# Choosing expert numbers on the vector engine alone, in 16-bit numbers, with cells of equal width in one operation

## The chip, the cores and the metric

The program runs on one core of a Trainium2 chip. A core has TensorE (PE: matrix products into PSUM), VectorE (DVE), ScalarE (ACT), GpSimd (POOL) and SyncE (SP), which run their own instruction streams and meet at semaphores, and DMA engines that move data. The metric is device time in microseconds (us), the median of several executions; durations within the program come from one execution that was profiled.

## The reference, cut to what matters

Two layers work on 2 x 1024 tokens of 128 numbers. The part in question is the product-key memory of the first layer. Each token has 8 heads; each head compares a query with two sets of 32 keys and keeps the best 8 of each. All sums of one from each set are scored, the best 8 pairs give 8 of 1024 experts, and the output mixes them:

```
sim = einsum('pbnhd,hkpd->pbnhk', q, keys)          # two sets of 32 keys
s, i = top_k(sim, 8); sx, sy = s[0], s[1]; ix, iy = i[0], i[1]
all_scores = sx[..., :, None] + sy[..., None, :]     # 8 x 8
all_idx = ix[..., :, None] * 32 + iy[..., None, :]
scores, pk = top_k(all_scores, 8)
idx = take_along_axis(all_idx, pk)
o = gelu(inputs . key_in[idx]) * softmax(scores)
out = sum(o * key_out[idx])
```

The second layer adds a linear recurrence with gates and a mixture of four experts with two chosen per token.

## The kernel before, in words

The program runs the first layer's state-space part first (lines up to about 720), and then one function, `memory_and_second_layer`, which holds everything here. It takes the 2048 tokens in four chunks (`STEPS`) of `CH` = 512, that is `TG` = 4 groups of 128 tokens on the partitions. The memory's choice of experts for chunk n is made one chunk ahead: `search(0)`, `select(0)` and `one_hots(0)` run ahead of the loop, and the loop's body `chunk(j, n)` with n = j + 1 handles the rest of chunk j and the choice for chunk n. The last chunk has no n.

On VectorE the order within a chunk is written out: `search(n)`, `normed(j)`, `select(n)`, `recur(j)`, `one_hots(n)`, `gate(j)`, `add_up(j)`.

- `search` finds the best 8 of each 32 similarities (L1083, L1090), and forms candidates. Since a pair (i, k) can be among the best 8 only if (i+1)(k+1) is at most 8, 20 cells are left (`NCELL`): for i = 0 to 7 the widths are 8, 4, 2, 2, 1, 1, 1, 1. For each i one addition writes scores (`cand`) and one writes expert numbers (`ecell`), for all 32 rows (`HG`, groups by heads) at once (L1099). Then the best 8 cells and their positions `pk` are found (L1106, L1111), `pk` is converted to floating point (L1114), and the largest score is subtracted (L1117) ahead of ScalarE's exponential.
- `positions`, on GpSimd, subtracts 0 to 19 from each position (L913): four operations of 64 x 20 elements a chunk, into two buffers.
- `select`, on VectorE, ends the softmax (L1123 to L1127) and then, for each group of tokens, has eight operations that test for zero and multiply by the expert numbers (L1133, 160 elements each), and one that sums over the 20 cells (L1137). The results are `esel`. TensorE transposes them (`turn`, L1341, L1344).
- `one_hots` turns expert numbers into one-hot rows and columns in 16-bit numbers (L1143 to L1172).
- On TensorE, `scatter` multiplies the one-hots (L1356), `mixed` forms the memory's output (L1367), and the rest are the second layer's products. `turn` stands behind three tiles of `hidden`.
- On GpSimd, `products` adds and multiplies ScalarE's evictions (L931, L940), `positions(j+1)` follows, then `hidden` (L922).
- `normed` (from L1179) adds the memory's output to the chunk and normalises it; it waits for L1367 (`o_mm`).

Names in the trace: `eq` and the intermediate expert numbers are views of `cw`, `esel` and (after the change) `pos` are views of `wp`, and `rb` and `cb` are views of `ecell`. Instructions of one engine meet at a semaphore only where a result of the engine's own is needed (`link`, `after`).

Of the kernel before, what the change touches and what calls it, by code (L numbers as in the profile page):

```python
# [719 lines left out]
H, NK, KD, TOPK = 8, 32, 128, 8  # L720
NE = NK * NK
TG = CH // P
STEPS = T // CH
PAIRS = TG // 2
RR, CC = P, NE // P
HG = TG * H

CELLS = [(i, TOPK // (i + 1)) for i in range(TOPK)]
NCELL = sum(n for _, n in CELLS)
SLOTS = 16  # L730
BANKS = P // SLOTS
WPARTS = 2
# [19 lines left out]
def memory_and_second_layer(nc, io, t, m):  # L752
# [5 lines left out]
    with ExitStack() as ctx:  # L758
        def sb(name, shape, dt=F32):
            return ctx.enter_context(nc.sbuf_tensor(name, shape, dt))  # L760

        def sem(name):
            return ctx.enter_context(nc.semaphore(name))
# [12 lines left out]
        cand = sb("cand", [P, HG, NCELL])  # L776
        ecell = sb("ecell", [P, HG, NCELL])
        sc8 = sb("sc8", [P, HG, TOPK])
        pk = sb("pk", [P, HG, TOPK], U32)
        pkf = pk[:].bitcast(F32)  # L780
        wsm = sc8
        zr = sb("zr", [P, HG])
        iota_c = sb("iota_c", [P, NCELL])
# [8 lines left out]
        cone = cw[:, :, WPARTS - 1]  # L792
        eq = cw[:].rearrange("p t a c -> p (t a c)").bitcast(F32)[:, 0:2 * H * TOPK * NCELL].rearrange(
            "p (b r c) -> p b r c", b=2, c=NCELL)
        ei, ri, ci = (eq[:, 0].bitcast(U32).rearrange("p r c -> p (r c)")[:, n * PAIRS * P:(n + 1) * PAIRS * P] for n in range(3))
        esel = wp[:, 0].rearrange("p t x -> p (t x)").bitcast(F32)
        rb, cb = (ecell[:].rearrange("p r c -> p (r c)").bitcast(F16)[:, n * PAIRS * P * 2:(n + 1) * PAIRS * P * 2].rearrange(
            "p (t x) -> p t x", x=2) for n in range(2))
# [52 lines left out]
        const_ok, xb_ok, sim_ok, top_ok, sc_ok, ex_ok = (sem(n) for n in ("const_ok", "xb_ok", "sim_ok", "top_ok", "sc_ok", "ex_ok"))  # L851
        pkf_ok, eq_ok, eqr_ok, tr_ok, ei_ok, hi_ok = (
            sem(n) for n in ("pkf_ok", "eq_ok", "eqr_ok", "tr2_ok", "ei_ok", "hi_ok"))
        hot_ok, s_mm, p_ok, o_mm, step_ok = (sem(n) for n in ("hot_ok", "s_mm", "p_ok", "o_mm", "pk_step"))
# [13 lines left out]
        with nc.Block() as block:  # L868
# [28 lines left out]
            def _(pool):  # L897
                nc.gpsimd.iota(iota_c[:], pattern=[[1, NCELL]], base=0, channel_multiplier=0,
                               allow_small_or_imprecise_dtypes=True).then_inc(const_ok, 1)
                nc.gpsimd.iota(iota_e[:], pattern=[[1, XE]], base=0, channel_multiplier=0,  # L900
# [3 lines left out]
                               allow_small_or_imprecise_dtypes=True).then_inc(const_ok, 1)  # L904

                def positions(n):

                    for g in range(TG):
                        pool.wait_ge(pkf_ok, n + 1)
                        if g >= 2:  # L910
                            pool.wait_ge(eqr_ok, TG * n + g - 1)
                        rows = pkf.rearrange("p r k -> p (r k)")[:, g * H * TOPK:(g + 1) * H * TOPK]
                        nc.gpsimd.tensor_tensor(eq[:, g % 2], rows[:, :, None].to_broadcast([P, H * TOPK, NCELL]),  # L913
                                                iota_c[:, None, :].to_broadcast([P, H * TOPK, NCELL]),
                                                ALU.subtract).then_inc(eq_ok, 1)

# [24 lines left out]

                positions(0)
                with pool.Fori(0, STEPS - 1) as j:
                    products(j)
                    positions(j + 1)
                    hidden(j)
# [100 lines left out]
            def _(dve):  # L1047
# [20 lines left out]
                def search(n, made):  # L1068
# [27 lines left out]
                    lo = 0  # L1096
                    for i, w in CELLS:
                        for dst, src in ((cand, s8), (ecell, f8)):
                            last = nc.vector.tensor_tensor(dst[:, :, lo:lo + w], src[0][:, :, i:i + 1].to_broadcast([P, HG, w]),  # L1099
                                                           src[1][:, :, 0:w], ALU.add)  # L1100
                        lo += w
                    link(last)
# [10 lines left out]
                    after()  # L1113
                    nc.vector.tensor_copy(pkf, pk[:]).then_inc(pkf_ok, 1)  # L1114
                    link(nc.vector.tensor_copy(zr[:], sc8[:, :, 0]))
# [3 lines left out]
                def select(n, made):  # L1119

                    link, after = links(n, step_ok, PER, made)
                    dve.wait_ge(ex_ok, n + 1)
                    link(nc.vector.tensor_reduce(zr[:], wsm[:], AX.X, ALU.add))  # L1123
                    after()
                    link(nc.vector.reciprocal(zr[:], zr[:]))
                    after()
                    link(nc.vector.tensor_tensor(wsm[:], wsm[:], zr[:, :, None].to_broadcast([P, HG, TOPK]), ALU.mult))  # L1127
                    for g in range(TG):
                        dve.wait_ge(eq_ok, TG * n + g + 1)
                        for h in range(H):  # L1130
                            found = eq[:, g % 2, h * TOPK:(h + 1) * TOPK]
                            cells = ecell[:, g * H + h, None, :].to_broadcast([P, TOPK, NCELL])
# [171 lines left out]
                nc.vector.tensor_scalar(ko[:], ko[:], 1.0 / WSCALE, None, ALU.mult).then_inc(ko_ok, 1)  # L1304
                dve.wait_ge(const_ok, 4)
                first = [0, 0]
# [13 lines left out]
            def _(pe):  # L1320
# [251 lines left out]
```

## Time and profile before

| | |
|---|---|
| median of 3 runs | 1163.68 us (1163.17 to 1168.18) |
| the profiled execution | 1162.9 us, its span 1161.1 us |
| busy, PE / DVE / ACT / POOL | 872.7 / 875.1 / 645.3 / 582.9 us |
| L913 (GpSimd, subtractions) | 38.6 us in 16 instructions |
| L1133 (VectorE, test and multiply) | 96 in the stretch from 600 us on: 36.5 us |

The span runs from the first instruction to the last. The engines work side by side, so busy times don't add up to the span: what counts in each stage is which engine the others wait for. The profile gives each instruction its start and its duration; on VectorE the next instruction can start shortly before the end shown for the one before.

### The profile page before, as it was taken

To read this page: it belongs to the slowest core of one execution; us is meant where nothing else is said; L and a number is where in the kernel's file an instruction comes from. 1 tells how busy PE (TensorE), PEld (TensorE's weight loads), DVE (VectorE), ACT (ScalarE), POOL (GpSimd) and SP (SyncE) were. 2 spreads that over 40 slices of the span, in tenths; PEclk is the share of its full clock that TensorE was granted. 3 is DMA by queue.
4 is the path that set the end of the run, shared out by engine and by line. 5 is a ranking of instruction groups with operands and counts; after the bars stand their busy time and mean duration, and the time that the engine had idled before them with its cause. 6 is when DMAs were issued, how large, how long until landed. Compare 5 with 4: busy or idle time off the path is not lost.

```text
span 1161.1 us, 14839 instructions
## 1 busy us (share of the span) xinstructions
PE 872.7 (75%) x4736; PEld 511.3 (44%) x4736; DVE 875.1 (75%) x2288; ACT 645.3 (56%) x1122; POOL 582.9 (50%) x379
## 2 busy tenths in 40 slices
PE   3767549889888898746113699958898588975998
PEld 2323234444444444443003446645366444665465
DVE  5676368999999999555999989589894998911201
ACT  4367779999999999442212273333633246322532
POOL 0011138999999999500205435473453736534233
PEclk9878859999999999976657789977999779996799
DMA  2151143143342512016000000000000000000000
GB/s 80 38 147 75 75 127 91 55 110 109 79 128 58 133 40 56 1 53 237 1 0 2 1 0 1 1 20 0 0 0 20 1 0 0 0 20 1 1 1 10
DMA packets 21995, 51.42 MB, mean 44 GB/s; under 512 B 3902, under 2 KB 10977, under 8 KB 21545
## 3 DMA queue, kind: packets, MB, share of 16 engines
q1 hardware_dynamic: 21929, 50.66, 14.9%
q8 instruction: 27, 0.44, 0.2%
q14 instruction: 39, 0.32, 0.1%
HBM read 39.90 MB, written 10.75 MB: 44 GB/s over the span
## 4 chain that ended last, share of the span: by engine, by line
DVE 25%; PE 22%; issue 3%; ACT 3%; POOL 2%; DMA 0%; DVEq 0%; ACTq 0%; SPq 0%; POOLq 0%
DVE rone L1161 6%; PE hps L1376 4%; DVE i L1090 4%; PE sps L1376 3%; PE sim L1393 3%; PE yps L1393 3%; DVE cw L1172 2%; DVE s L1083 2%; DVE pk L1111 2%; DVE ecell L1099 1%; PE sps L1334 1%; DVE cand L1099 1%; DVE cw L1133 1%; POOL sm L931 1%; POOL gg L940 1%
## 5 line engine op out<-in xcount | busy, mean ns | idle before, releaser
L625 POOL TENSOR_TENSOR hc<-hst,cb 128x1024 f32<-128x1024 f32 x128 | 299.9, 2372 | 52.1 <-DVE hst L587 50.8
L587 DVE TENSOR_TENSOR_SCAN hst<-dA,dbx 128x1024 f32<-128x1024 f32 x128 | 286.2, 2274 | 9.1 <-issue 5.6
L922 POOL TENSOR_TENSOR hid<-hid,h 128x512 f32<-128x512 f32 x88 | 134.9, 1542 | 151.4 <-ACT h L993 151.4
L558 ACT ACTIVATE prod<-uT,BT 128x256 f32<-128x256 f32 x442 | 188.3, 494 | 4.1 <-PE dbx L507 3.6
L507 PEld LDWEIGHTS dbx<-ident,prod 128*128 128x128 f32 x1024 | 112.5, 143 | 147.8 <-DVE hst L587 90.8
L507 PE MATMUL dbx<-ident,prod 128*128 128x128 f32 x1024 | 142.1, 283 | 41.3 <-DVE hst L587 27.3
L569 ACT ACTIVATE dA<-dtr,Au 128x1024 f32<-128x1024 f32 x128 | 145.3, 1136 | 1.4 <-DVE hst L587 1.3
L531 PE MATMUL yps<-hc,red 128*64 128x512 f32 x512 | 137.7, 617 | 3.4 <-POOL hc L625 3.4
L969 ACT ACTIVATE ev<-sps 128x512 f32<-128x512 f32 x64 | 37.8, 597 | 123.0 <-PE sps L1356 86.0
L1161 DVE TENSOR_TENSOR rone<-ecell,iota_r 128x2048 f16<-128x2048 f16 x64 | 98.7, 1618 | 0.0
L931 POOL TENSOR_TENSOR sm<-ev 128x256 f32<-128x256 f32 x64 | 46.7, 731 | 100.2 <-ACT ev L969 92.4
L913 POOL TENSOR_TENSOR cw<-pk,iota_c 128x1280 f32<-128x1280 f32 x16 | 38.6, 2425 | 108.8 <-DVE pk L1114 70.3
L1376 PE MATMUL sps<-x2T,w 128*128 128x512 f32 x176 | 84.6, 604 | 8.6 <-ACT h L993 8.6
L1376 PE MATMUL hps<-x2T,w 128*128 128x512 f32 x176 | 85.7, 610 | 2.5 <-ACT gg L961 2.1
L1356 PE MATMUL sps<-cw,rone 128*128 128x32 f16 x1024 | 48.0, 213 | 43.5 <-ACT ev L969 21.4
L190 POOL TENSOR_TENSOR u_t<-dt_t,xc 128x1024 f32<-128x1024 f32 x6 | 16.7, 2798 | 111.0 <-DVE dt_t L347 111.0
L992 ACT ACTIVATE hid<-sps 128x512 f32<-128x512 f32 x44 | 26.3, 599 | 82.6 <-PE sps L1376 77.3
L1356 PEld LDWEIGHTS sps<-cw,rone 128*128 128x128 f16 x1024 | 42.7, 111 | 54.4 <-ACT ev L969 25.9
L1367 PE MATMUL yps<-ko,gg 128*128 128x128 f32 x256 | 36.9, 317 | 24.6 <-POOL gg L940 24.6
L1376 PEld LDWEIGHTS sps<-x2T,w 128*128 128x128 f32 x176 | 32.7, 192 | 50.4 <-issue 29.4
L1376 PEld LDWEIGHTS hps<-x2T,w 128*128 128x128 f32 x176 | 33.5, 194 | 47.8 <-issue 32.9
L1262 DVE SCALAR_TENSOR_TENSOR xc<-yps,xw,xc 128x128 f32<-128x128 f32 x32 | 9.0, 344 | 58.0 <-PE yps L1393 57.6
(236 smaller groups left out, 1570.7 us busy)
## 6 DMA issues: line engine op xcount, KB each, us to landing
cb<-scr_c SPq DMA_DIRECT2D x64, 256.0 KB, 4.0
dtr<-scr_dt SPq DMA_DIRECT2D x32, 256.0 KB, 5.8
scr_xc<-xc SPq DMA_DIRECT2D x8, 512.0 KB, 3.1
scr_dt<-dt_t SPq DMA_DIRECT2D x8, 512.0 KB, 4.4
xch<-scr_xc SPq DMA_DIRECT2D x8, 512.0 KB, 4.9
w<-w_dram SPq DMA_DIRECT2D x1, 2816.0 KB
w<-w_dram SPq DMA_DIRECT2D x1, 1408.0 KB
scr_x<-x SPq DMA_DIRECT2D x2, 512.0 KB, 3.2
```

The costliest lines, as they stand in the source:

```text
L507: last = nc.tensor.transpose(dbx[k % 2][:, n * P:(n + 1) * P], prod[:, g % NP, n, q].rearrange("t i e -> t (i e)"), t["ident"][:])
L531: last = nc.tensor.matmul(yps[q // 2][E64 * j:E64 * j + E64, cols], m["red"][:], hc[:, (k + j) % NHC, cols], start=False, stop=(p == NPAIR ...
L558: ins = nc.scalar.activation(out, u_, ACT.Copy, scale=b_)
L569: nc.scalar.activation(dA[:, k % NA], m["dtr"][:, q], ACT.Exp, scale=m["Au"][:, u, QE * p + q:QE * p + q + 1]).then_inc(dA_ok, 1)
L587: nc.vector.tensor_tensor_scan(hst[:, k % NH], dA[:, k % NA], dbx[k % 2][:], 0.0, ALU.mult, ALU.add).then_inc(scan_ok, 1)
L625: nc.gpsimd.tensor_tensor(hc[:, k % NHC], hst[:, k % NH], cb[:, g % NC_], ALU.mult).then_inc(hc_ok, 1)
L922: nc.gpsimd.tensor_tensor(h, h, h3[:, i % 2], ALU.mult).then_inc(hid_ok, 1)
L931: nc.gpsimd.tensor_tensor(sm[:, k % 2], ev[:, k % 2, 0], ev[:, k % 2, 1], ALU.add).then_inc(sum_ok, 1)
L1161: last = nc.vector.tensor_tensor(out, idx[:, t0:t0 + span, None, :].to_broadcast([P, span, half, 2]), iota_r[:, 0:cols].rearrange("p (c x) ...
L1356: last = nc.tensor.matmul(sps[k % 2][:, :, :, :, s].rearrange("r w b c -> r (w b c)"), rone[:, tok], cw[:, tok].rearrange("p w c -> p (w c ...
L1376: ins = nc.tensor.matmul(hbank[i % 2][w], w13[:, w, p, k * P:(k + 1) * P], x2T[:], start=True, stop=True)
L1393: last = nc.tensor.matmul(ybank[q][:, g], hid[:, k, blk], w2[:, p, k], start=False, stop=(k == tile0 + FULL - 1))
```

## The change

`CELL_BLOCKS` lists runs of cells of equal width: (0, 1, 8), (1, 1, 4), (2, 2, 2), (4, 4, 1), as first i, count, width. Each run is one addition for scores and one for expert numbers, so sixteen additions become eight, and the expert numbers are written as 16-bit floating point (whole numbers up to 1023). GpSimd's subtractions and its counter of 20 positions are gone, with the semaphores between the two engines. VectorE instead writes each position twice, as a 16-bit pair (`pos`), compares the pairs with a 16-bit counter (four operations of 64 x 20 elements), multiplies with the expert numbers (four), adds the upper half of the 20 cells to the lower (one operation for all 256 rows) and sums the 10 that are left (one reduction). `turn` waits for that one reduction.

```
+CELL_BLOCKS = [(i, sum(v == w for _, v in CELLS), w) for i, w in CELLS if i == 0 or CELLS[i - 1][1] != w]
...
-        eq = cw[:]...bitcast(F32)[:, 0:2 * H * TOPK * NCELL].rearrange("p (b r c) -> p b r c", b=2, c=NCELL)
+        eq = cw[:].rearrange("p t a c -> p (t a c)")[:, 0:HG * TOPK * NCELL].rearrange("p (r c) -> p r c", c=NCELL)
+        pos = wp[:, 1]
+        ecell = ecells[:].bitcast(F16)[:, 0:HG * NCELL].rearrange("p (r c) -> p r c", c=NCELL)
...
-                def positions(n):
...
-                        nc.gpsimd.tensor_tensor(eq[:, g % 2], rows[:, :, None].to_broadcast([P, H * TOPK, NCELL]),
-                                                iota_c[:, None, :].to_broadcast([P, H * TOPK, NCELL]),
-                                                ALU.subtract).then_inc(eq_ok, 1)
...
-                positions(0)
                 with pool.Fori(0, STEPS - 1) as j:
                     products(j)
-                    positions(j + 1)
                     hidden(j)
...
-                    for i, w in CELLS:
+                    for i, m_, w in CELL_BLOCKS:
                         for dst, src in ((cand, s8), (ecell, f8)):
-                            last = nc.vector.tensor_tensor(dst[:, :, lo:lo + w], src[0][:, :, i:i + 1].to_broadcast([P, HG, w]),
-                                                           src[1][:, :, 0:w], ALU.add)
-                        lo += w
+                            block = [P, HG, m_, w]
+                            last = nc.vector.tensor_tensor(dst[:, :, lo:lo + m_ * w].rearrange("p r (i c) -> p r i c", c=w),
+                                                           src[0][:, :, i:i + m_, None].to_broadcast(block),
+                                                           src[1][:, :, None, 0:w].to_broadcast(block), ALU.add)
+                        lo += m_ * w
...
-                    nc.vector.tensor_copy(pkf, pk[:]).then_inc(pkf_ok, 1)
+                    nc.vector.tensor_copy(pos, pk[:].rearrange("p r k -> p (r k)")[:, :, None].to_broadcast([P, HG * TOPK, 2]))
...
                     for g in range(TG):
-                        dve.wait_ge(eq_ok, TG * n + g + 1)
-                        for h in range(H):
...
-                            last = nc.vector.scalar_tensor_tensor(out=found, in0=found, scalar=0.0, in1=cells,
-                                                                  op0=ALU.is_equal, op1=ALU.mult)
-                        link(last)
-                        after()
-                        nc.vector.tensor_reduce(esel[:, g * H * TOPK:(g + 1) * H * TOPK], eq[:, g % 2], AX.X, ALU.add).then_inc(eqr_ok, 1)
+                        at = slice(g * H * TOPK, (g + 1) * H * TOPK)
+                        wide_ = [P, H * TOPK, NCELL // 2, 2]
+                        last = nc.vector.tensor_tensor(eq[:, at].rearrange("p r (c x) -> p r c x", x=2), pos[:, at, None, :].to_broadcast(wide_),
+                                                       iota_r[:, 0:NCELL].rearrange("p (c x) -> p c x", x=2)[:, None].to_broadcast(wide_),
+                                                       ALU.is_equal)
+                    link(last)
+                    after()
+                    for g in range(TG):
+                        found = eq[:, g * H * TOPK:(g + 1) * H * TOPK].rearrange("p (h k) c -> p h k c", k=TOPK)
+                        cells = ecell[:, g * H:(g + 1) * H, None, :].to_broadcast([P, H, TOPK, NCELL])
+                        last = nc.vector.tensor_tensor(found, found, cells, ALU.mult)
+                    link(last)
+                    after()
+                    link(nc.vector.tensor_tensor(eq[:, :, 0:NCELL // 2], eq[:, :, 0:NCELL // 2], eq[:, :, NCELL // 2:NCELL], ALU.add))
+                    after()
+                    nc.vector.tensor_reduce(esel, eq[:, :, 0:NCELL // 2], AX.X, ALU.add).then_inc(eqr_ok, 1)
...
-                    pe.wait_ge(eqr_ok, TG * n + TG)
+                    pe.wait_ge(eqr_ok, n + 1)
```

## Rows read from the trace of the kernel before

**Rows 1.** Busy us (instructions) in a stretch: PE, PEld, DVE, ACT, POOL; granted clock; DMA.
```profile
572.00:593.00 21.00, 1.09 (x4) 0.72 (x4) 19.14 (x40) 0.35 (x1) 5.05 (x2) 0.50 0.00 0
```

**Rows 2.** Waits from 530 to 625 us: total us, times, longest.
```profile
PE trps L1341 <- DVE wp L1137: 37.0, 1, 37.0
```

**Rows 3.** VectorE in order of time ahead of the loop: start, duration, instruction.
```profile
565.39 2.59 DVE L1117 TENSOR_TENSOR sc<-sc,zr 128x256 f32<-128x256 f32 x1
567.90 2.30 DVE L1310 TENSOR_TENSOR coef<-a_col 128x1 f32<-128x1 f32 x1
570.24 0.15 DVE L1311 TENSOR_SCALAR coef<-coef 128x1 f32<-128x1 f32 x1
...
573.23 0.42 DVE L1127 TENSOR_TENSOR sc<-sc,zr 128x256 f32<-128x256 f32 x1
573.57 1.97 DVE L1133 SCALAR_TENSOR_TENSOR cw<-cw,ecell 128x160 f32<-128x160 f32 x8
...
576.97 4.12 DVE L1133 SCALAR_TENSOR_TENSOR cw<-cw,ecell 128x160 f32<-128x160 f32 x8
...
590.08 1.49 DVE L1137 TENSOR_REDUCE wp<-cw 128x64 f32<-128x1280 f32 x1
```

**Rows 4.** GpSimd in order of time ahead of the loop.
```profile
565.34 4.84 POOL L913 TENSOR_TENSOR cw<-pk,iota_c 128x1280 f32<-128x1280 f32 x2 [45.17 <-DVE pk L1114]
```

**Rows 5.** VectorE at the start of the normalisation, steps 1 to 4.
```profile
658.42 0.68 DVE L1179 TENSOR_TENSOR xc<-xc,yps 128x512 f32<-128x512 f32 x1
...
796.03 0.67 DVE L1179 TENSOR_TENSOR xc<-xc,yps 128x512 f32<-128x512 f32 x1
...
932.77 2.58 DVE L1117 TENSOR_TENSOR sc<-sc,zr 128x256 f32<-128x256 f32 x1
935.27 0.67 DVE L1179 TENSOR_TENSOR xc<-xc,yps 128x512 f32<-128x512 f32 x1
...
1069.33 0.69 DVE L1179 TENSOR_TENSOR xc<-xc,yps 128x512 f32<-128x512 f32 x1 [35.71 <-PE yps L1367]
```

**Rows 6.** TensorE, the memory's output in steps 1 to 4.
```profile
647.71 8.87 PE L1367 MATMUL yps<-ko,gg 128*128 128x128 f32 x64 [6.17 <-POOL gg L940]
...
785.33 9.98 PE L1367 MATMUL yps<-ko,gg 128*128 128x128 f32 x64 [6.17 <-POOL gg L940]
...
924.05 8.94 PE L1367 MATMUL yps<-ko,gg 128*128 128x128 f32 x64 [6.17 <-POOL gg L940]
...
1060.14 9.15 PE L1367 MATMUL yps<-ko,gg 128*128 128x128 f32 x64 [6.13 <-POOL gg L940]
```

**Rows 7.** VectorE in step 2, behind the selection.
```profile
818.97 0.17 DVE L1202 TENSOR_REDUCE z_col<-sim 128x4 f32<-128x16 f32 x1
...
827.37 0.42 DVE L1143 CAST cw<-trps 128x256 uint32<-128x256 f32 x1 [4.64 <-PE trps L1344]
```

**Rows 8.** VectorE ahead of the loop, additions of cells (first, two more, last of sixteen).
```profile
554.51 0.42 DVE L1099 TENSOR_TENSOR cand<-s,s 128x256 f32<-128x256 f32 x1
...
555.19 0.28 DVE L1099 TENSOR_TENSOR cand<-s,s 128x128 f32<-128x128 f32 x1
...
555.59 0.22 DVE L1099 TENSOR_TENSOR cand<-s,s 128x64 f32<-128x64 f32 x1
...
557.00 0.22 DVE L1099 TENSOR_TENSOR ecell<-i,i 128x32 f32<-128x32 f32 x1
```

**Rows 9.** VectorE ahead of the loop, one-hots and their products.
```profile
597.57 18.25 DVE L1161 TENSOR_TENSOR rone<-ecell,iota_r 128x2048 f16<-128x2048 f16 x16
615.85 4.91 DVE L1172 TENSOR_TENSOR cw<-cw,wp 128x1024 f16<-128x1024 f16 x8
```

**Rows 10.** VectorE ahead of the loop, conversion of the positions.
```profile
564.96 0.29 DVE L1114 CAST pk<-pk 128x256 f32<-128x256 uint32 x1
```

**Rows 11.** GpSimd in step 1, ahead of and beside the additions of cells.
```profile
638.04 0.72 POOL L940 TENSOR_TENSOR gg<-sm,gg 128x256 f32<-128x256 f32 x1
...
639.73 0.90 POOL L940 TENSOR_TENSOR gg<-sm,gg 128x256 f32<-128x256 f32 x1
```

More of the change, by code:

```diff
@@ L776, in memory_and_second_layer @@
         cand = sb("cand", [P, HG, NCELL])
-        ecell = sb("ecell", [P, HG, NCELL])
+        ecells = sb("ecell", [P, HG * NCELL])
         sc8 = sb("sc8", [P, HG, TOPK])
         pk = sb("pk", [P, HG, TOPK], U32)
-        pkf = pk[:].bitcast(F32)
         wsm = sc8
         zr = sb("zr", [P, HG])
-        iota_c = sb("iota_c", [P, NCELL])
         off = sb("off", [P, 1])
@@ L792, in memory_and_second_layer @@
         cone = cw[:, :, WPARTS - 1]
-        eq = cw[:].rearrange("p t a c -> p (t a c)").bitcast(F32)[:, 0:2 * H * TOPK * NCELL].rearrange(
-            "p (b r c) -> p b r c", b=2, c=NCELL)
-        ei, ri, ci = (eq[:, 0].bitcast(U32).rearrange("p r c -> p (r c)")[:, n * PAIRS * P:(n + 1) * PAIRS * P] for n in range(3))
+        eq = cw[:].rearrange("p t a c -> p (t a c)")[:, 0:HG * TOPK * NCELL].rearrange("p (r c) -> p r c", c=NCELL)
+        ei, ri, ci = (cw[:].rearrange("p t a c -> p (t a c)").bitcast(U32)[:, n * PAIRS * P:(n + 1) * PAIRS * P] for n in range(3))
         esel = wp[:, 0].rearrange("p t x -> p (t x)").bitcast(F32)
-        rb, cb = (ecell[:].rearrange("p r c -> p (r c)").bitcast(F16)[:, n * PAIRS * P * 2:(n + 1) * PAIRS * P * 2].rearrange(
+        pos = wp[:, 1]
+        ecell = ecells[:].bitcast(F16)[:, 0:HG * NCELL].rearrange("p (r c) -> p r c", c=NCELL)
+        rb, cb = (ecells[:].bitcast(F16)[:, n * PAIRS * P * 2:(n + 1) * PAIRS * P * 2].rearrange(
             "p (t x) -> p t x", x=2) for n in range(2))
@@ L851, in memory_and_second_layer @@
         const_ok, xb_ok, sim_ok, top_ok, sc_ok, ex_ok = (sem(n) for n in ("const_ok", "xb_ok", "sim_ok", "top_ok", "sc_ok", "ex_ok"))
-        pkf_ok, eq_ok, eqr_ok, tr_ok, ei_ok, hi_ok = (
-            sem(n) for n in ("pkf_ok", "eq_ok", "eqr_ok", "tr2_ok", "ei_ok", "hi_ok"))
+        eqr_ok, tr_ok, ei_ok, hi_ok = (sem(n) for n in ("eqr_ok", "tr2_ok", "ei_ok", "hi_ok"))
         hot_ok, s_mm, p_ok, o_mm, step_ok = (sem(n) for n in ("hot_ok", "s_mm", "p_ok", "o_mm", "pk_step"))
@@ L897, in _ @@
             def _(pool):
-                nc.gpsimd.iota(iota_c[:], pattern=[[1, NCELL]], base=0, channel_multiplier=0,
-                               allow_small_or_imprecise_dtypes=True).then_inc(const_ok, 1)
                 nc.gpsimd.iota(iota_e[:], pattern=[[1, XE]], base=0, channel_multiplier=0,
@@ L904, in _ @@
                                allow_small_or_imprecise_dtypes=True).then_inc(const_ok, 1)
-                def positions(n):
[L908 to L912, printed above, removed]
-                        nc.gpsimd.tensor_tensor(eq[:, g % 2], rows[:, :, None].to_broadcast([P, H * TOPK, NCELL]),
-                                                iota_c[:, None, :].to_broadcast([P, H * TOPK, NCELL]),
-                                                ALU.subtract).then_inc(eq_ok, 1)
                 def hidden(j):
@@ L1128, in select @@
                     for g in range(TG):
-                        dve.wait_ge(eq_ok, TG * n + g + 1)
-                        for h in range(H):
-                            found = eq[:, g % 2, h * TOPK:(h + 1) * TOPK]
-                            cells = ecell[:, g * H + h, None, :].to_broadcast([P, TOPK, NCELL])
-                            last = nc.vector.scalar_tensor_tensor(out=found, in0=found, scalar=0.0, in1=cells,
-                                                                  op0=ALU.is_equal, op1=ALU.mult)
-                        link(last)
-                        after()
-                        nc.vector.tensor_reduce(esel[:, g * H * TOPK:(g + 1) * H * TOPK], eq[:, g % 2], AX.X, ALU.add).then_inc(eqr_ok, 1)
+                        at = slice(g * H * TOPK, (g + 1) * H * TOPK)
[14 more added lines that the diff above has]
+                    nc.vector.tensor_reduce(esel, eq[:, :, 0:NCELL // 2], AX.X, ALU.add).then_inc(eqr_ok, 1)
                 def one_hots(n, made):
@@ L1304, in _ @@
                 nc.vector.tensor_scalar(ko[:], ko[:], 1.0 / WSCALE, None, ALU.mult).then_inc(ko_ok, 1)
-                dve.wait_ge(const_ok, 4)
+                dve.wait_ge(const_ok, 3)
                 first = [0, 0]
```

## The prediction

> **What bounds the kernel now.** I read the page's busy shares first, then the busy time by stage, the longest waits, and the order of instructions on VectorE (DVE), GpSimd (POOL) and TensorE (PE) around the changed lines. The choice of expert numbers runs four times: once ahead of the second layer's loop, where nothing else is left to do, and three times inside it, a chunk ahead. The two places have different limits.
>
> Ahead of the loop, VectorE is the only road. In the stage that holds the first selection it is busy 19.14 us of 21, TensorE 1.09, ScalarE 0.35 [rows 1], and TensorE's longest wait is for the last reduction of the selection, 37.0 us [rows 2]. GpSimd works there only on the subtractions that VectorE waits for. So every microsecond off VectorE counts in full. GpSimd also slows it: the subtraction of L1117 begins 0.05 us after GpSimd begins its first pair and takes 2.59 us, while the product of L1127, of the same shape, takes 0.42 with GpSimd idle; L1310 handles one column and takes 2.30 [rows 3, 4]. Two of the four selection groups meet another GpSimd subtraction and take 4.12 us where the undisturbed ones take 1.97 [rows 3].
>
> Inside the loop another limit is close by. VectorE starts the normalisation at L1179 when its search is over and TensorE has ended L1367. L1367 ends at 647.71 + 8.87 = 656.58, at 795.31 and at 932.99 [rows 6]; L1179 starts at 658.42, 796.03 and 935.27 [rows 5]. So VectorE is late by 1.84, 0.72 and 2.28 us, and no more than that is to be had from a shorter search. In the fourth step, which searches for nothing, the start follows the end of L1367 (1069.29) by 0.04 us [rows 5, 6]: this is the delay that stays. Behind the normalisation the selection isn't the limit: the recurrence behind it begins at 818.97 and ends at 822.73, and VectorE then idles 4.64 us until TensorE has transposed at its own place in its order [rows 7].
>
> **The change part by part.** *Additions of cells.* Sixteen become eight: two of 256 elements and six of 128, each pair now giving one 32-bit and one 16-bit result. Undisturbed, two of 256 take 0.68 us from start to start (554.51 to 555.19) and two of 128 take 0.40 (to 555.59) [rows 8]; 0.68 + 1.20 and 0.08 for the last one's end make 1.96, where now 554.51 to 557.22 is 2.71. Gain 0.75 ahead of the loop. No row has an addition of this kind with a 16-bit result; I take it at the 32-bit price. Ends: nothing gained, or 1.4 if a 16-bit result halved four of the eight and more.
>
> *Positions as pairs.* The conversion of 256 elements, 0.29 us [rows 10], now writes 512. It costs between nothing and another 0.29; I take 0.15.
>
> *GpSimd's subtractions go.* L1117 then takes the 0.34 that L1127 shows up to its successor's start, and L1310 about the 0.15 of L1311, also one column [rows 3]. Today 565.39 to 570.24 is 4.85, so the gain is 4.35. The first counter of positions that goes with them is written while GpSimd and VectorE wait for other things, and costs or gives nothing.
>
> The Trainium skill says of this (SBUF — State Buffer, SBUF: two separate sides) that VectorE operations with two SBUF inputs and GpSimd operations take one port pair for the whole instruction, and the other engine is blocked meanwhile. The 2.59 beside 0.42 agrees with it; what it would do to GpSimd in the loop is rival 3.
>
> *Selection.* Today it takes from 573.57 to 590.08 + 1.49 = 591.57, that is 18.0 us [rows 3]. It becomes four comparisons and four products of 1280 16-bit elements, one fold of 2560 results and one reduction of 2560. The one-hots are the same kind of operation with the same pairs: sixteen of 2048 take 18.25 us, 1.141 each, and eight products of 1024 take 4.91, 0.614 each [rows 9]. The difference is 0.515 ns an element and 0.087 us fixed, so 1280 take 0.746 and 2560 take 1.405. The reduction of 1280 takes 1.49 [rows 3]; twice that is 2.98, less one fixed part 2.9. With three waits for a result of the engine's own, 0.1 each, the sum is 8 x 0.746 + 1.405 + 2.9 + 0.3 = 10.6, a gain of 7.4. The dear end: the products, whose cells are read in rows of 20, and the fold, in rows of 10, are of no form that a row shows. At the pace of the 32-bit additions (0.14 us for 128 more elements, 1.09 ns each [rows 8]) 1280 take 1.46 and 2560 take 2.86, which costs 4 x 0.71 + 1.45 = 4.3. I take the one-hot price, since types and pairing are those of the one-hots. The cheap end: a reduction of 16-bit elements at double pace, 1.3 less.
>
> Ahead of the loop: 0.75 - 0.15 + 4.35 + 7.4 = 12.35 us.
>
> *In the loop*, the search shortens in the additions and at L1117. In the third step, the tightest, L1117 starts at 932.77 today [rows 5]. Even if eight additions took as long there as sixteen, the search would end at 932.77 + 0.15 + 0.42 = 933.34, 0.35 behind L1367; the 0.75 that they give undisturbed is more than that, and beside GpSimd's products, where each can be made to wait, fewer additions should give no less. The normalisation then starts 0.04 behind L1367 in all three steps: 1.80 + 0.68 + 2.24 = 4.72 us. Everything behind it hangs on the normalised rows (their transposes, the gates, the transposes of the expert numbers, the one-hots), so the steps move as a whole. The selection's own 7.4 us is worth nothing in the loop: it only lengthens the idle 4.64 ahead of L1143 [rows 7]. That GpSimd has no subtractions there gives no more than is counted, since its next work waits for ScalarE's tiles.
>
> The sum is 12.35 + 4.72 = 17.07. The profiled execution took 1162.9 us (span 1161.1); 1145.8 is left. The median of the three runs is 0.8 above the profiled one, so I predict **1146.6 us**.
>
> **Rivals.**
> 1. *The selection becomes the bound (slower).* VectorE takes over the comparison that GpSimd did. Ahead of the loop it decides from 18.0 + 4.35 + 0.6 = 22.9 us on; in the loop when selection and recurrence (3.76) end after the transposes: from 818.97 - 18.0 = 800.97 to 827.37 [rows 7] there is 26.4, less the recurrence 22.6. With 15,360 elements handled this is 1.5 ns each. For: at GpSimd's price for its comparison (4.84 us for two of 1280, 1.89 ns [rows 4]) it would take 29.0, that is 6.1 more ahead of the loop and 6.4 in each step; less the 4.72, 1163.7 + 6.1 + 19.2 - 4.7 = 1184.3. Against: no undisturbed VectorE row of 16-bit elements is above 0.6 ns.
> 2. *Products and fold at the 32-bit pace.* 4.3 more: 1150.9. If the comparisons too, 2.9 more: 1153.8. Against: the one-hot rows.
> 3. *GpSimd pays in the loop.* The additions get wider. GpSimd's 0.72 us product takes 0.90 at worst beside one today [rows 11]. If each addition blocked it for its whole length, 2 x 0.42 + 6 x 0.28 = 2.5 us a step [rows 8], L1367 would start later by as much: 7.5 in three steps, 1154.1. The rule of the Trainium skill named above, taken at its word, gives this. Against: 0.18 is all that shows today.
> 4. *The loop gives nothing*, because a wait of TensorE or ScalarE behind the normalisation takes up the 4.72: 1151.3. For: VectorE and TensorE pass the lead to each other in these steps. Against: no independent wait stands in that stretch of the chain.
> 5. *The change doesn't do what it says:* the 16-bit forms all run at the 32-bit pace and the loop gives nothing, 1158.5.
>
> **How the numbers follow.** Chances: the forecast 0.68, of which some 0.1 is up to 5 us below it (reduction at double pace, GpSimd less disturbed, TensorE's clock, since L1367 itself takes 8.87 to 9.98 [rows 6]); rival 2 0.10; rival 3 0.06; rival 4 0.11; rival 5 0.03; rival 1 0.02. The forecast's own range is 1142.5 to 1149; rivals 2 and 4 are needed in the range, so it goes from 1142 to 1153. About 0.5%, 5.8 us, is what a measurement of this kernel can tell from no change: slower takes rival 1, 0.02; within takes rival 5 and the tail of rival 3, 0.04; faster takes the rest, 0.94.
>
> **What would show it.** The last reduction ahead of the loop should end some 12 us earlier against the start of the search; L1117 should take about 0.42 everywhere; comparisons and products 0.75 to 0.83 each, the fold about 1.4, the reduction 2.8 to 3.0; L1179 should start within 0.1 us of the end of L1367 in each step; VectorE's idle time for TensorE's transposes should grow to 10 us and more. I am wrong if the products show 1.4 us, if GpSimd's products in the loop take longer by more than half a microsecond in all, or if the steps get no shorter although the normalisation starts on time.

## The result

The changed kernel takes 1147.57 us (median of 4 runs, 1146.04 to 1147.98), the kernel before 1165.93 in the runs beside it (1163.17 to 1168.39): a ratio of 0.9841, 95% interval 0.9810 to 0.9871. The profiled execution took 1147.15 us, its span 1145.1, which is 16.0 less than the 1161.1 before. VectorE's busy time fell from 875.1 to 827.5 us, GpSimd's from 582.9 to 545.5. The line numbers after the change are lower: L1103 is the old L1117, L1172 the old L1179, L1360 the old L1367, L1136 the old L1143, L1067 the old L1083. Each experiment below has line numbers of its own; the names of the tiles tell which operation it is.

VectorE ahead of the loop, in order of time (start, duration, instruction), with the kernel after the change:

```profile
554.90 0.42 DVE L1084 TENSOR_TENSOR cand<-s,s 128x256 f32<-128x256 f32 x1
555.25 0.42 DVE L1084 TENSOR_TENSOR ecell<-i,i 128x256 f16<-128x256 f32 x1
...
556.59 0.28 DVE L1084 TENSOR_TENSOR ecell<-i,i 128x128 f16<-128x128 f32 x1
...
564.62 0.43 DVE L1100 CAST wp<-pk 128x512 f16<-128x512 uint32 x1
...
565.18 0.43 DVE L1103 TENSOR_TENSOR sc<-sc,zr 128x256 f32<-128x256 f32 x1
565.52 0.15 DVE L1303 TENSOR_TENSOR coef<-a_col 128x1 f32<-128x1 f32 x1
...
569.05 3.02 DVE L1117 TENSOR_TENSOR cw<-wp,iota_r 128x1280 f16<-128x1280 f16 x4
572.10 3.03 DVE L1125 TENSOR_TENSOR cw<-cw,ecell 128x1280 f16<-128x1280 f16 x4
575.17 1.49 DVE L1128 TENSOR_TENSOR cw<-cw 128x2560 f16<-128x2560 f16 x1
576.70 2.82 DVE L1130 TENSOR_REDUCE wp<-cw 128x256 f32<-128x2560 f16 x1
```

The selection now runs from 569.05 to 579.52, 10.5 us, where [rows 3] give 18.0. The two instructions that GpSimd held up for 2.59 and 2.30 us take 0.43 and 0.15. An addition takes 0.42 or 0.28 whether its result has 32 or 16 bits. From the conversion ahead of the additions to the first one-hot product of the loop it is 54.38 us (554.37 to 608.75), before 66.84 (553.98 to 620.82): 12.46 less.

VectorE at the start of the normalisation and ahead of the one-hots in the loop (the bracket is the idle time in front and what ended it):

```profile
646.43 0.69 DVE L1172 TENSOR_TENSOR xc<-xc,yps 128x512 f32<-128x512 f32 x1 [4.71 <-PE yps L1360]
...
677.90 0.42 DVE L1136 CAST cw<-trps 128x256 uint32<-128x256 f32 x1 [10.23 <-PE trps L1337]
...
783.27 0.69 DVE L1172 TENSOR_TENSOR xc<-xc,yps 128x512 f32<-128x512 f32 x1 [2.88 <-PE yps L1360]
...
919.94 0.69 DVE L1172 TENSOR_TENSOR xc<-xc,yps 128x512 f32<-128x512 f32 x1 [2.74 <-PE yps L1360]
```

TensorE's L1360 in the three steps:

```profile
636.53 9.76 PE L1360 MATMUL yps<-ko,gg 128*128 128x128 f32 x64 [6.24 <-POOL gg L926]
...
773.66 9.47 PE L1360 MATMUL yps<-ko,gg 128*128 128x128 f32 x64 [6.30 <-POOL gg L926]
...
910.46 9.34 PE L1360 MATMUL yps<-ko,gg 128*128 128x128 f32 x64 [6.29 <-POOL gg L926]
```

VectorE now waits for TensorE in every step and starts 0.14 us behind it (636.53 + 9.76 = 646.29), where it was late by 1.84, 0.72 and 2.28 [rows 5, 6]. Its idle time for the transposes went from 4.64 [rows 7] to 10.23. But L1360 isn't as it was [rows 6]: 0.89 longer in step 1, 0.51 shorter in step 2, 0.40 longer in step 3. The steps in parts (the marks, as they are called below), worked out from the start of the last operation of `add_up` (L1268 of before; in step 1 the first one-hot product), the start and end of L1367, the start of the normalisation and of the one-hots:

| us, before / after | step 1 | step 2 | step 3 | step 4 |
|---|---|---|---|---|
| products, to L1367 | 26.89 / 27.78 | 31.26 / 29.76 | 30.68 / 29.87 | 27.22 / 26.94 |
| L1367 | 8.87 / 9.76 | 9.98 / 9.47 | 8.94 / 9.34 | 9.15 / 8.95 |
| VectorE late by | 1.84 / 0.14 | 0.72 / 0.14 | 2.28 / 0.14 | 0.04 / 0.04 |
| normalisation to one-hots | 30.12 / 31.47 | 31.34 / 31.33 | 31.65 / 31.53 | 88.33 / 88.27 |
| one-hots to the end | 65.53 / 66.00 | 66.00 / 65.99 | 66.00 / 66.00 | (to the end) |
| step | 133.25 / 135.15 | 139.30 / 136.69 | 139.55 / 136.88 | 124.74 / 124.20 |

The loop gave 3.92 us. The lateness gave 4.42, the products' stage 1.70 more, and three things took back 2.20: L1367 0.58, the stretch from normalisation to one-hots 1.22, the rest of the steps 0.40. With the 12.46 ahead of the loop that is 16.38; the span got 16.0 shorter, since the conversion itself began 0.39 us later (554.37 for 553.98).

Step 1 lost 3.60 us beside its 1.70 of lateness. Of these, 3.13 (0.89 in the products' stage, 0.89 in L1367, 1.35 in the stretch behind) stand beside a lower granted clock of TensorE; for L1367 it was 0.83 before and 0.75 after. The other 0.47, behind the one-hots, doesn't go with the clock, which was 0.97 there before and 1.00 after; its cause stays open. In the view of busy time by stage the granted clock is the sixth figure after the length, behind the busy times of PE, PEld, DVE, ACT and POOL. The products' stage and the stretch from the normalisation to the one-hots of step 1, before:

```profile
620.80:647.70 26.90, 13.52 (x260) 11.07 (x260) 26.70 (x218) 9.45 (x16) 22.95 (x32) 0.75 0.01 2
...
656.60:688.50 31.90, 26.99 (x69) 12.86 (x69) 27.76 (x64) 19.35 (x27) 11.06 (x6) 0.84 0.00 0
```

and after:

```profile
608.70:636.50 27.80, 16.20 (x260) 13.13 (x260) 27.52 (x253) 9.56 (x16) 22.98 (x32) 0.62 0.01 2
...
646.30:677.90 31.60, 28.43 (x69) 13.30 (x69) 18.51 (x37) 17.69 (x25) 2.26 (x2) 0.78 0.00 0
```

The same TensorE instructions stand in these stretches, at 0.75 and 0.84 of the full clock before, 0.62 and 0.78 after. The kernel with three comparisons below has the same work in the first of them, and took 26.97 us for it at 0.75. Why the clock was lower at the head of step 1 in the changed kernel stays open.

The gain in the products' stages of steps 2 and 3 begins elsewhere. The search's first operation in the loop, by line and form (count, busy time, mean; then idle time in front), before:

```profile
L1083 DVE MAX8 s<-sim 128x8 f32<-128x32 f32 x192 | 20.1, 188 | 1.8 <-issue 1.8
```

and after:

```profile
L1067 DVE MAX8 s<-sim 128x8 f32<-128x32 f32 x192 | 19.9, 181 | 0.0
```

Where the stall stood, VectorE in order of time at the head of step 2, before:

```profile
757.27 1.36 DVE L1083 MAX8 s<-sim 128x8 f32<-128x32 f32 x13
...
759.46 0.39 DVE L1083 MAX8 s<-sim 128x8 f32<-128x32 f32 x3 [0.82 <-issue]
```

VectorE stood still for 0.82 us behind the 13th of these operations, the 1.8 of the group less this being step 3's 1.0, for nothing that the profile shows; TensorE's next similarities, and GpSimd's products behind them, waited for it. That stall is gone. TensorE at this place, before:

```profile
762.75 1.42 PE L1327 MATMUL sim<-weff,h 128*128 128x512 f32 x2 [3.16 <-DVE i L1090]
763.97 3.36 PE L1356 MATMUL sps<-cw,rone 128*128 128x32 f16 x64
```

and after:

```profile
751.68 1.13 PE L1320 MATMUL sim<-weff,h 128*128 128x512 f32 x2 [2.29 <-DVE i L1074]
752.64 1.10 PE L1349 MATMUL sps<-cw,rone 128*128 128x32 f16 x32
```

TensorE waited 0.87 us longer before, and then took 3.36 us for 64 one-hot products at a granted clock of 0.57. After the change they take 2.45 us (752.64 to 755.09) at 1.00. So the stall alone doesn't make the 1.50 us that this stage gained; the rest goes with TensorE's clock behind the longer wait. Step 3 shows the same (3.34 us at 0.55 before, 2.45 at 1.00 after) and gained 0.81.

### The profile page after: what moved, and what is told of

The parts are those of the page before. It is cut to its first block, busy times and chain, and to the rows that moved or that the text cites. A ratio compares the mean times of both kernels' runs of the same rounds, so it can differ in the third digit from the quotient of the medians.

```text
span 1145.1 us, 14669 instructions
## 1 busy us (share of the span) xinstructions
PE 875.6 (76%) x4736; PEld 511.2 (45%) x4736; DVE 827.5 (72%) x2152; ACT 645.3 (56%) x1122; POOL 545.5 (48%) x362
## 4 chain that ended last, share of the span: by engine, by line
issue 26%; PE 12%; POOL 11%; DVE 5%; ACT 1%; POOLq 0%; DVEq 0%; ACTq 0%
POOL hid L908 5%; POOL gg L926 4%; DVE rone L1154 2%; PE hps L1369 2%; POOL sm L917 2%; PE sps L1369 2%; PE yps L1360 2%; PE sim L1386 1%; PE yps L1386 1%; DVE cw L1165 1%; PE sps L1327 0%; PE yps L1384 0%; PE sim L1384 0%; PE sim L1419 0%; PE sim L1418 0%
## 5 line engine op out<-in xcount | busy, mean ns | idle before, releaser
L1360 PE MATMUL yps<-ko,gg 128*128 128x128 f32 x256 | 37.5, 320 | 24.7 <-POOL gg L926 24.7
L1360 PEld LDWEIGHTS yps<-ko,gg 128*128 128x128 f32 x256 | 36.8, 235 | 25.3 <-POOL gg L926 25.3
```

Of the source, the lines that this page charges most:

```text
L1360: last = nc.tensor.matmul(yps[:, g], gg[:, c, g], ko[:, c], start=(c == 0), stop=(c == CC - 1))
```

## The experiments

**The additions alone.** The kernel before with

```
-                    for i, w in CELLS:
+                    for i, m_, w in CELL_BLOCKS:
...
```

> The kernel before with the eight additions of equal width alone (32-bit numbers, GpSimd's subtractions and the old selection kept). Theory (ahead of the loop VectorE's time counts in full; in the loop only its lateness behind L1367 counts): 0.75 us ahead of the loop, and in the three steps the search ends 2.3, 2.3 and 1.4 us earlier, of which 1.8, 0.7 and 1.4 can be had: 4.6 us less than the kernel before in all. Rival, the loop gives nothing: 0.8 less. Rival, all of VectorE's saved time counts: 6.8 less.

Measured: 1159.6 us (9 runs), ratio 0.9934 (0.9908 to 0.9960) to 1165.39, so 5.8 less, where I expected 4.6. The profiled execution, 1155.1, is among the shortest; in its step 3 the stretch from the normalisation to the one-hots took 28.41 us, where it was 31.65. Ahead of the loop 66.09 for 66.84, 0.75 less. In the loop the lateness went in all three steps, to 0.14, so the search gained more than the 1.4 that I expected of the third. Step 2, VectorE:

```profile
791.49 2.58 DVE L1120 TENSOR_TENSOR sc<-sc,zr 128x256 f32<-128x256 f32 x1
794.82 0.69 DVE L1182 TENSOR_TENSOR xc<-xc,yps 128x512 f32<-128x512 f32 x1 [0.74 <-PE yps L1370]
```

The subtraction is still held up to 2.58 us and no longer matters. The stall at the head of the steps is gone here as well, with eight VectorE instructions fewer in a step. The theory that VectorE's saved time counts wherever it is saved asked for 6.8, which lies within the interval of the total, but the rows speak against it: what the search gained beyond the lateness shows as the 0.74 us of idle time ahead of L1182.

**The selection alone.** The changed kernel with the sixteen additions:

```
-CELL_BLOCKS = [(i, sum(v == w for _, v in CELLS), w) for i, w in CELLS if ...]
+CELL_BLOCKS = [(i, 1, w) for i, w in CELLS]
```

> The changed kernel with the sixteen additions of the kernel before (16-bit selection kept, no subtraction on GpSimd). Theory: ahead of the loop 0.75 us more than the changed kernel; in the loop the search ends later by about 2 us, which the 2.8 us that VectorE waits for L1360 in steps 2 and 3 cover: 0.8 us more than the changed kernel in all, so this and the additions alone give more than 16 together, since both are paid out of the same lateness. Rival, the parts add up: 16.0 less the 4.6 of the additions alone, so 4.6 more than the changed kernel.

Measured: 1147.39 us (1146.51 to 1147.68), as the changed kernel within their ranges. By the marks it is 55.20 ahead of the loop, 0.82 more, and again a lateness of 0.14 in each step. So either half of the change takes the whole lateness; in the loop they don't add up.

**The comparisons three and six times over.** The changed kernel with

```
+                    for _ in range(3):      # and range(6)
                         for g in range(TG):
                             ... ALU.is_equal)
```

> The changed kernel with the four comparisons made three times over (the result is the same), 6.1 us more on VectorE in each of four selections. Theory: the selection's time counts ahead of the loop and is hidden in the loop behind TensorE's transposes, where VectorE idles 10 us: 6.1 us more than the changed kernel. Rival, it counts in the loop too: 24 us more.

> The changed kernel with the comparisons made six times over, 15.2 us more in each selection. Theory (in the loop the selection is free up to VectorE's idle time for the transposes, 10.2 to 12.3 us): 15.2 more ahead of the loop, and 3 to 5 more from the normalisation to the transposes in each of three steps, read from the same marks, unless TensorE's clock there differs. Rival, hidden in the loop whatever its length: 15.2 in all. Rival, all counts: 61.

Measured with three: 1146.26 us (1143.61 to 1152.54), 1.3 less than the changed kernel and not 6.1 more. Ahead of the loop it is what was expected: 60.51 for 54.38, 6.13 more. In the loop the lateness is as it was, and VectorE still waits for the transposes, in step 1:

```profile
654.68 9.15 DVE L1118 TENSOR_TENSOR cw<-wp,iota_r 128x1280 f16<-128x1280 f16 x12
...
678.17 0.42 DVE L1137 CAST cw<-trps 128x256 uint32<-128x256 f32 x1 [3.21 <-PE trps L1338]
```

But the stretch from the normalisation to the one-hots took 28.46 us in steps 1 and 2 of the profiled run, 33.20 in step 3, where the changed kernel takes 31.3 to 31.5. The granted clock was 0.88, 0.88 and 0.74, in the changed kernel 0.78 in all three. So the total of this run says little of the comparisons: TensorE's clock paid back what they cost. With six: 1171.33 us (1169.04 to 1175.29), 23.8 more. Ahead of the loop 69.72, 15.3 more; the stretch takes 35.98, 36.83 and 35.30. Here VectorE is past its room. Step 1, VectorE and then TensorE:

```profile
689.37 2.82 DVE L1131 TENSOR_REDUCE wp<-cw 128x256 f32<-128x2560 f16 x1
...
697.41 0.40 DVE L1137 CAST cw<-trps 128x256 uint32<-128x256 f32 x1
```

```profile
692.54 0.38 PE L1338 MATMUL trps<-ident,sc 128*128 128x128 f32 x2
```

The transposes end at 692.92, and the one-hots begin 4.5 us later, behind the recurrence, with no wait of VectorE. So the selection is free in the loop only up to the transposes.

**GpSimd's subtractions put back.** The changed kernel with two of them a chunk, into the idle one-hot buffer:

```
+                def positions(n):
+                    pool.wait_ge(pk_ok, n + 1)
+                    for g in range(2):
+                        nc.gpsimd.tensor_tensor(p_out[:, g], p_in0[:, :, None].to_broadcast([P, H * TOPK, NCELL]), ...
```

> The changed kernel with two subtractions of GpSimd back in each chunk, of the old shape, started by the conversion of the positions; nobody uses their results. Theory: they hold up the subtraction of the largest score and the one-column operation behind it ahead of the loop, L1117 and L1310 of before: 4.35 us more there; in the loop L1103 takes 2.6 again, but the search still ends ahead of L1360, so nothing: 4.35 us more than the changed kernel. Rival, GpSimd is not what made those two long: 0. Rival, it counts in each step: 4.35 + 3 x 2.2 = 10.9 more.

Measured: 1145.94 us (1142.28 to 1152.12), 1.6 less than the changed kernel within a wide range, where I expected 4.35 more; in steps 1 and 2 of the profiled run the stretch from the normalisation to the one-hots took 28.5 again. Ahead of the loop it is 56.55, 2.17 more and not 4.35. VectorE there and in step 2, then GpSimd ahead of the loop:

```profile
565.24 0.43 DVE L1120 TENSOR_TENSOR sc<-sc,zr 128x256 f32<-128x256 f32 x1
565.58 2.31 DVE L1321 TENSOR_TENSOR coef<-a_col 128x1 f32<-128x1 f32 x1
...
777.40 2.58 DVE L1120 TENSOR_TENSOR sc<-sc,zr 128x256 f32<-128x256 f32 x1
...
780.36 0.69 DVE L1190 TENSOR_TENSOR xc<-xc,yps 128x512 f32<-128x512 f32 x1 [0.38 <-PE yps L1378]
```

```profile
565.26 4.92 POOL L914 TENSOR_TENSOR rone<-p_in,iota_c 128x1280 f32<-128x1280 f32 x2 [44.46 <-DVE wp L1117]
```

Here the subtraction began 0.02 us ahead of GpSimd's pair and got through in 0.43; the one-column operation behind it was held up. Of the pair, GpSimd's first took 2.61 us and its second 2.35. In the kernel before GpSimd was ahead by 0.05, and both were. So it is GpSimd that holds them up, by about 2.2 us for each one that it catches. The Trainium skill (SBUF — State Buffer, SBUF: two separate sides) has whichever of the two starts first keep the shared port pair for its whole instruction; the 0.43 here and the 2.59 of the kernel before agree with it. In the loop the hold-up is back at 2.58 us, and hidden.

**Unused products on TensorE.** In the totals with three comparisons and with GpSimd's subtractions, TensorE's clock weighed more than the edit, and no term of mine contains it. These kernels change nothing but what TensorE does while it waits: 22 products ahead of the loop; four in each step between the one-hot products and L1360; one of half length and two whole in the two short waits of the stretch behind it; and all of the last two kinds. Each product stands in the trace as two instructions. The two short waits in the changed kernel, step 1:

```profile
649.59 1.10 PE L1401 MATMUL sim<-ident,hid 128*128 128x128 f32 x4 [0.72 <-DVE hid L1188]
652.45 2.07 PE L1405 MATMUL hps<-x2T,wx 128*128 128x512 f32 x2 [1.76 <-ACT x2T L992]
```

```
+                    for c in range(4):            # before the wait for GpSimd's last product
+                        nc.tensor.matmul(hps[0][:], kinT[:, c], t["xnT"][:, 0:CH], start=True, stop=True)
...
+                    nc.tensor.matmul(hps[0][:, 0:256], kinT[:, 0], t["xnT"][:, 0:256], start=True, stop=True)
                     for g in range(TG):
                         pe.wait_ge(x2_ok, TG * j + g + 1)
...
+                    for c in range(2):
+                        nc.tensor.matmul(hps[0][:], kinT[:, c], t["xnT"][:, 0:CH], start=True, stop=True)
                     pe.wait_ge(x2T_ok, j + 1)
...
```

> The changed kernel with 22 products on TensorE ahead of the loop, behind the first transposes of expert numbers, into a PSUM bank that nobody reads; they run beside the first one-hots, where TensorE has nothing to do. Theory (the first step of the changed kernel is long because TensorE enters it at the lower of its two clock levels, 0.62 of full in the products' stage against 0.75 before): step 1 shortens from 135.2 to 133 or less, the rest stays, 2 to 3 us less in all. Rival, the first step's length has nothing to do with what TensorE did before: 0. Rival, the products end late and hold up the step: 2 or more us longer.

> The changed kernel with four products on TensorE in each step, between the last one-hot product and L1360, into a PSUM bank that nobody reads, in the 6.2 us in which TensorE waits for GpSimd. Theory (TensorE's clock behind this wait decides how long L1360 and the chain up to the transposes take: 9.5 and 31.5 us in the changed kernel, but 8.9 and 28.5 in two steps of the kernel with three comparisons): L1360 8.4 to 8.9 and the chain 28.5 in every step, about 11 us less than the changed kernel. Rival, which level comes is chance and not what TensorE did: no step changes for good, 0 plus or minus 3. Rival, the products themselves hold up L1360: up to 0.6 us longer a step.

> The kernel with four unused products ahead of L1360 in each step, and three more in the two short waits of TensorE that follow (for the normalised rows, 0.7 us, and for ScalarE's copy of their transposes, 1.8 us). Theory (what TensorE did in the wait ahead sets its clock in the stage behind): L1360 7.4 as with the four alone, and the chain from the normalisation to the transposes of expert numbers 28.5 in every step, where it was 30.2, 30.1 and 33.1: 8 less than with the four alone, about 1131. Rival, the level in the chain isn't set by these short waits: as with the four alone, 1139. Rival, the added products hold up the chain: 0.1 to 0.5 a step longer.

> The changed kernel with the three unused products in the two short waits alone, none ahead of L1360. Theory: L1360 stays at 9 to 9.8, the chain goes from 31.5 to 28.5 in the three steps: 9 less than the changed kernel, 1138. Rival, the chain's level is set by the longer wait ahead of L1360: the chain stays at 31.5, 1147.

| kernel | us (range) | L1360, steps 1 to 4 | normalisation to one-hots |
|---|---|---|---|
| changed | 1147.57 (1146.04 to 1147.98) | 9.76, 9.47, 9.34, 8.95 | 31.47, 31.33, 31.53 |
| 22 ahead of the loop | 1147.42 (1146.60 to 1148.53) | 9.78, 9.48, 9.50, 9.12 | 31.49, 31.33, 31.34 |
| four ahead of L1360 | 1138.66 (1134.57 to 1142.13) | 7.42, 7.41, 7.41, 7.41 | 30.16, 30.10, 33.14 |
| in the two short waits | 1122.67 (1121.80 to 1125.59) | 9.64, 9.15, 9.03, 9.35 | 25.21, 25.22, 26.91 |
| both | 1120.52 (1115.24 to 1125.34) | 7.41 in all | 26.91, 28.60, 26.91 |

The 22 products moved nothing. TensorE was busy with them and with the similarities behind them, then idle for 6 us; the products' stage ran at 0.62 as in the changed kernel, and step 1 took 135.17 us, in the changed kernel 135.15:

```profile
581.23 20.52 PE L1451 MATMUL hps<-xnT,kinT 128*128 128x512 f32 x44
601.60 1.88 PE L1320 MATMUL sim<-weff,h 128*128 128x512 f32 x4
609.45 3.61 PE L1349 MATMUL sps<-cw,rone 128*128 128x32 f16 x64 [5.97 <-DVE cw L1165]
```

The others did. Four ahead of L1360 took off 8.9 us, where I had expected some 11: L1360 got shorter than expected, and the stretch behind it not short enough. Both together came to 1120.52, not to the 1131 that I had expected. Stretch by stretch, four ahead of L1360, in step 1 (L1360, then normalisation to one-hots):

```profile
637.70:645.10 7.40, 7.40 (x65) 7.40 (x66) 5.08 (x58) 1.70 (x2) 0.00 (x0) 1.00 0.00 1
645.10:675.40 30.30, 27.13 (x69) 12.99 (x69) 18.41 (x38) 17.71 (x25) 2.28 (x2) 0.83 0.00 1
```

and with the products in the two short waits alone:

```profile
636.70:646.40 9.70, 9.70 (x65) 9.66 (x66) 5.10 (x59) 1.70 (x2) 0.00 (x0) 0.76 0.01 3
646.40:671.70 25.30, 24.28 (x75) 11.70 (x74) 18.41 (x38) 17.60 (x25) 2.27 (x2) 1.00 0.00 1
```

A granted clock of 1.00 is the upper level, 2.4 GHz, throughout; a figure between 0.5 and 1 is time at both. With four products in the wait ahead, L1360 runs wholly at the upper level and takes 7.41. With products in the two short waits, the stretch behind takes 25.2 in steps 1 and 2 at a granted clock of 1.00 and 26.9 in step 3 at 0.94, not the 28.5 that I had taken for its shortest. That theory was right in kind, 3.3 us short in two steps and 1.6 in the third, and 15 us in the total. The rival that the longer wait ahead of L1360 sets the level in the stretch fell: with four products there the stretch was at 0.83 and took 30. Why both together give the stretch 26.9 to 28.6 (at 0.94 and 0.88 in steps 1 and 2) and not 25.2 stays open.

**The same products in the kernel before.**

> The kernel before, unchanged but for the same three unused products in TensorE's two short waits. With TensorE's clock raised in both, the difference to the changed kernel with these products (1122.7) is the change's own gain. Theory: 12.4 ahead of the loop, 4.4 of lateness behind L1367 and about 2 for VectorE's stall at the head of each step: 17 to 19, so 1140 to 1142. Rival, the changed kernel's loop gained nothing of its own: 12.4, so 1135. Rival, the waits of before are longer (VectorE is late), so that the products don't raise the clock there: 1150 or more.

Measured: 1151.41 us (1149.34 to 1154.06), ratio 0.9879 (0.9844 to 0.9913). The difference to the changed kernel with them, 1122.67, is 28.7 us, more than the 17 to 19 of my theory and than the 18.4 without them. By the marks of the two profiled runs, 12.4 of it lie ahead of the loop, 9.1 in the stretch from the normalisation to the one-hots, 3.6 in the lateness and 3.7 in the products' stages, less 2.8 behind the one-hots. In step 2 TensorE's clock was up, and yet the stretch took 28.9 us, since the old selection had become its limit; in step 3 it was the same, in step 1 not yet. The stage, then VectorE and TensorE:

```profile
794.70:823.60 28.90, 27.44 (x83) 12.88 (x81) 28.14 (x64) 21.43 (x30) 11.88 (x7) 1.00 0.00 0
```

```profile
818.18 0.17 DVE L1202 TENSOR_REDUCE z_col<-sim 128x4 f32<-128x16 f32 x1
...
824.16 0.40 DVE L1143 CAST cw<-trps 128x256 uint32<-128x256 f32 x1
```

```profile
820.10 0.38 PE L1344 MATMUL trps<-ident,sc 128*128 128x128 f32 x2
```

VectorE idles no time ahead of L1143; the transposes had ended 3.7 us before. With TensorE at a granted clock of 0.78 to 0.83, as in the kernel before, the selection's 7.4 us were hidden in the loop; with TensorE at 1.00 about half of them, 3.7 us a step (28.9 for 25.2), aren't. The products' stage took 32.0 us there against 29.7 to 29.9, with the stall at the head of the steps still in place (0.90 and 1.07 us).

**A second fold,** 10 cells to 5:

```
+                    link(nc.vector.tensor_tensor(eq[:, :, 0:NCELL // 4], eq[:, :, 0:NCELL // 4], eq[:, :, NCELL // 4:NCELL // 2], ALU.add))
+                    after()
```

> The changed kernel with a second fold, 10 cells to 5, ahead of the reduction. Theory (only the selection ahead of the loop counts): one addition of 1280 elements and one more wait, 0.85, for a reduction of 1280 elements instead of 2560, 1.33 less: the selection ahead of the loop 0.5 us shorter, the loop as it was. Rival, rows of 5 elements don't run at the doubled pace: 0.2 longer.

Measured: 1147.22 us (1146.74 to 1148.28), which can't be told from the changed kernel; ahead of the loop it is 54.64, 0.26 more. The rival was right:

```profile
576.68 1.56 DVE L1130 TENSOR_TENSOR cw<-cw 128x1280 f16<-128x1280 f16 x1
578.28 1.49 DVE L1132 TENSOR_REDUCE wp<-cw 128x256 f32<-128x1280 f16 x1
```

1280 16-bit elements take 1.56 us here, 0.76 in the comparisons and products. The rows have 5 elements, and the second operand starts 10 bytes into its row; which of the two costs the doubled pace wasn't told apart. The Trainium skill (Advanced Engine Details and Errata, 2x-1p Requirements) asks for a start on a multiple of 4 bytes, with which the 1.56 agrees.

**The fastest parts together:** unused products in all three waits, and the second fold.

> The kernel with the unused products in all three waits and a second fold: the fastest parts together. Theory: the second fold gave nothing ahead of the loop, so as the one with the products in all three waits, 1120.5, within 2. Rival: 0.5 less for the fold, which can't be told from it.

Measured: 1118.92 us (6 runs, 1114.40 to 1122.39), ratio 0.9598 (0.9570 to 0.9627) to the kernel before. This is less than either kernel of the change, by the products alone: the second fold costs 0.26 ahead of the loop here too (54.63), and the 1.6 to the kernel without it is within the ranges.

## Why the prediction held, and where it didn't

The time came out 1.0 us above the forecast. The gain was forecast as 17.07; it is 18.4 between the medians, 15.8 between the profiled executions and 16.4 by the marks.

*Ahead of the loop* the sum was 12.35 and the marks give 12.46. Additions: 1.96 predicted, 1.97 measured (554.90 to 556.87), with the 16-bit results at the 32-bit price. Positions as pairs: 0.15 against 0.13, the change in the time to the next start (0.34 for 0.21). GpSimd's subtractions: 4.35 against 4.32 (565.18 to 565.71 for 4.85). Selection: 10.6 against 10.5, with the products and the fold at the one-hot price (0.76, 1.49) and the reduction at 2.82. Rival 2 is out with this.

*In the loop* the term was 4.72, and the loop gave 3.92; the near agreement is luck in part, since two things that the sum doesn't hold are in it, with opposite signs. The lateness went as forecast but for the delay that stays, which is 0.14 in these steps and not the 0.04 of step 4, so 4.42. The step that failed is "so the steps move as a whole", that everything behind the normalisation keeps its length. In step 1, where 1.7 us of lateness were gained, the products' stage, L1367 and the stretch behind it got longer at a lower clock of TensorE, and the step grew by 1.9. That the clock can do this is shown by the unused products; why it was lower here isn't. And the stall at the head of the steps, which I had not looked at, fell away and, with the clock behind it, gave 1.5 and 0.8 in the products' stages of steps 2 and 3. That the body's length is what removes the stall is argued, not shown: the kernels without it have 8 to 34 VectorE instructions fewer in a step, and the kernel before with unused products, which has none fewer, keeps it.

*The selection's own 7.4 us is worth nothing in the loop*: so it was in this kernel (VectorE idles 10.23), and three comparisons confirm it. But it holds only at the clock that TensorE had. The kernel before with the unused products shows the old selection as the limit in the two steps in which TensorE runs at its upper level, and six comparisons show what lies beyond the room.

*Rivals.* Rival 1 came with six comparisons and not before. Rival 3, GpSimd paying for the wider additions, didn't come: its products beside them take 0.91 at most, as 0.90 before [rows 11], and the 64 of L926 together 47.2 us, 46.8 before. Rival 4, that a wait behind the normalisation takes up the loop's gain, was partly what step 1 did, by the clock and not by a wait. Rival 5 is out with the rows of the selection.

## What to carry to other kernels

Price an edit by the place where it stands: the shorter selection was worth all of its 7.5 us where nothing else ran and nothing in the loop. There the shorter search was worth only what VectorE was late behind TensorE, so that two halves of the change each took the whole of it. Before trusting "hidden", ask at which clock the cover runs: here the cover was TensorE at a granted clock of about 0.8, and raising it made the hidden work the limit. Where a chain on TensorE is broken by short waits, look at the granted clock of the stretch around them: here it was worth 24.9 us, more than the edit under study.

## What the runs showed of the hardware

- Three unused products in two waits of 0.7 and 1.8 us took the granted clock of the stretch around them from 0.78 to 1.00 in step 1 and the kernel from 1147.57 to 1122.67; four in the 6.2 us ahead of L1360 took that from between 8.95 and 9.76 us down to 7.4. Twenty-two products, with 6 us of idle time between them and the work they were meant for, did nothing.
- The same kernel's stretch from the normalisation to the one-hots took 28.46 in two steps, at a granted clock of 0.88, and 33.20 in a third, at 0.74, with the same instructions on TensorE.
- GpSimd's two-input operation holds up a two-input VectorE operation to its own end, 2.3 to 2.6 us for work of 0.15 or 0.43: one that began 0.05 us after GpSimd's was caught, one that began 0.02 us ahead was not.
- A 16-bit addition of 1280 elements in rows of 5, one operand 10 bytes into its row, takes 1.56 us; a comparison or product of 1280 in rows of 20 takes 0.76, and an addition of 2560 in rows of 10 takes 1.49.
